# Eight warm-up products on TensorE, and two sums over a weight moved down VectorE's order

## The chip, the cores and the metric

The kernel runs on all 8 cores of one Trainium2 chip. Each core computes 128 of the 1024 tokens of the output; the cores don't talk to each other. The metric is the device time in microseconds of the slowest core, as the median of several runs. Engines are named as in the profile: PE (TensorE), PEld (its weight loads), DVE (VectorE), ACT (ScalarE), POOL (GpSimd) and SP (SyncE, which issues most loads).

## The reference, cut to what matters

One decoder layer in float32, batch 4, 256 tokens of width 256. Three blocks, each with a residual and a layer norm: a state-space block (Mamba), an attention that mixes channels with a context, and a feed-forward block with quantized weights.

```python
proj = einsum('blh,eh->bel', x, Win);  hs, gate = proj[:, :512], proj[:, 512:]
hs = silu(conv4(hs, Wconv) + bconv)                  # causal, four taps, per channel
ssm_p = einsum('bdl,pd->blp', hs, Wx)                # 128 of dt_in, 16 of B, 16 of C
dt = softplus(dt_in @ Wdt.T + bdt)
h_t = exp(A * dt_t) * h_(t-1) + dt_t * B_t * hs_t    # 512 channels x 16 states
y_t = sum_n h_t[n] * C_t[n]
x = layernorm(x + ((y + hs * D) * silu(gate)) @ Wout.T)
x = layernorm(x + attention(x, ctx))
# w -> round(w / mean|w|) clipped to -1..1, times mean|w|; activations to 8 bits
x = layernorm(x + bitlinear(silu(bitlinear(x, W1)), W2))
```

What the change touches serves two lines of it: the warm-up products compute nothing that is used, and the moved sums are parts of mean|w| of W1.

## The kernel before

A core holds 256 positions (T): 128 tokens of its own and the 128 before them, since the recurrence runs along them. The 512 channels of hs are four chunks of 128 partitions, c = 0 to 3. The 16 states are taken in pairs, so that the recurrence is 4 x 8 = 32 steps, each one scan on VectorE over 2 x 256 elements (`scan_states`, L1016).

There is no scheduler. Each engine runs its own list in the order in which it is written, and semaphores tie them together. An instruction that waits holds up all behind it on its engine.

Before the first scan comes a prologue, which the change is about. SyncE issues the loads in a fixed order: xT, vec, win3, ident, win1, win2, wx, wbc, wdt, then w1 (1 MB) and more (L276; `win` is the part of Win for hs, a chunk each, and win0 is issued by ScalarE). TensorE runs `warm_up` (L317): products of a tile of ones, 128x128 by 128x128, into the bank that later takes bc, where they are overwritten. Then `proj` for c = 0, 3, 1, 2 (L325), each when its win has landed: two float32 products, which the trace shows as four records (a float32 product leaves two). ScalarE makes the first tap and the silu of each chunk (L624, L633), VectorE the other three taps of chunks 0, 1 and 2 (L915), GpSimd those of chunk 3. For each chunk, in the order 0, 1, 3, 2, TensorE adds one product to xdt (L343, `wx`) and one to bc (L352, `wbc`). When the fourth is in, VectorE copies xdt to dtin (L935) and bc to SBUF (L946). From dtin comes dt: TensorE (L389), softplus on ScalarE (L652), then the decays (L713). From bc come Bt, by a transposition (L361, L950), and the rows of C and B, which SyncE stores to HBM and reads back as broadcasts (L293 to L301). u is dt times hs (L974), and uT its transpose (L978). The scan's input terms are products of uT with diagonal matrices of B (`diag_B`, L956 by VectorE for the first pair, L840 by GpSimd for pairs 1 to 6), on TensorE (L450). The result h is multiplied by C on GpSimd (`apply_c`, L866) and summed over states on TensorE (L470).

The mean of |W1| needs four sums, one per quarter of w1 (`abs_w1(i)`, L968, 128x512 to 128x1). The first waits for the load of w1. Sums 2 and 3 stand between scans (slots 2 and 4), and the mean is taken at slot 11.

Of the kernel before, what the change touches and what calls it, by code (L numbers as in the profile page):

```python
# [93 lines left out]
HIGH_PAIRS = 7  # L94
PIECES = 4

WARM_UP = 3
FILL = {"acc": 14, "up": 13}


def decoder_layer(nc, xT_d, win_d, vec_d, ident_d, wx_d, wing_d, wbc_d, wdt_d, ctxT_d, wqk_d, wnat_d, woutT_d,
                  w1_d, w2_d, c_d, b_d, out_d):
    with ExitStack() as ctx:
# [135 lines left out]
        def read(name):  # L239
            return bank_read[BANK[name]]  # L240

        def bank(name):
            return banks[BANK[name]][:, :]

        def wait_full(eng, name):
            eng.wait_ge(full(name), TURN[name] + 1)

        def wait_read(eng, name):
            eng.wait_ge(read(name), TURN[name] + 1)
# [13 lines left out]
        def piece(tile, i):  # L263
            size = tile.shape[1] // PIECES
            return slice(i * size, (i + 1) * size)
# [46 lines left out]
        def _(pe):  # L312
            def warm_up():

                pe.wait_ge(ones_ready, 1)
                for _ in range(WARM_UP):
                    nc.tensor.matmul(bank("bc")[:, 0:P], ones[:, 0:P], ones[:, 0:P], start=True, stop=True)  # L317
# [580 lines left out]
        def _(dve):  # L898
# [21 lines left out]
            def earlier_taps(*chunks):  # L920

                for j in range(1, K):
                    for c in chunks:
                        a = earlier_tap(c, j)
                        if j < K - 1:
                            a.then_inc(taps_done[c], 1)
                        else:
                            a.then_inc(read(f"proj{c}"), 1)
                    if j < K - 1:
                        for c in chunks:  # L930
                            dve.wait_ge(taps_done[c], j)

            def read_xdt():
                wait_full(dve, "xdt")
                nc.vector.tensor_copy(dtin[:, :], bank("xdt")[:, 0:T]).then_inc(read("xdt"), 1)  # L935

            def gate_silu():
                dve.wait_ge(gtanh_ready, 1)
                nc.vector.scalar_tensor_tensor(out=g2[:, :], in0=gth[:, :], scalar=1.0, in1=bank("gate"), op0=ALU.add,
                                               op1=ALU.mult).then_inc(read("gate"), 1)  # L940

            def read_bc():
                wait_full(dve, "bc")

                dve.wait_ge(mask_ready, 1)
                nc.vector.tensor_tensor(bc[:, :], bank("bc")[0:BC_ROWS, 0:T], bc_mask[:, :], ALU.mult).then_inc(read("bc"), 1)  # L946

            def read_bcT():
                wait_full(dve, "bcT")
                nc.vector.tensor_copy(Bt[:, :, :], bank("bcT")[:, 0:2 * BC_ROWS].rearrange("p (h r) -> p h r", h=2)[:, :, B_ROW:B_ROW + N]  # L950
                                      ).then_inc(read("bcT"), 1)
                wait_read(dve, "bcT")

            def first_B_diagonals(half):
                for n in range(2):
                    a = nc.vector.tensor_scalar(diag_B[:, half, n, :], ident[:, :], Bt[:, half, n:n + 1], None, ALU.mult)  # L956
                a.then_inc(diag_low_ready, 1)
# [7 lines left out]
            def abs_w1(i):  # L965
                if i == 0:
                    dve.wait_ge(ld["w1"], 16)
                nc.vector.tensor_reduce(wsum[:, i:i + 1], w1f[:, piece(w1f, i)], AX.X, ALU.add,  # L968
                                        apply_absolute_value=True).then_inc(wabs_ready[0], 1)

            def dt_times_hs(c):

                wait_dt(dve, c)
                nc.vector.tensor_tensor(u[:, c, :], dt[:, c, :], hs[:, c, :], ALU.mult).then_inc(u_ready[c], 1)  # L974

            def read_uT0():
                wait_full(dve, "uT0")
                nc.vector.tensor_copy(uT[:, 0, :, :].rearrange("p h d -> p (h d)"),  # L978
                                      bank("uT0")[:, 0:T]).then_inc(read("uT0"), 1)

            def energy_max():
                wait_full(dve, "energy")
                link(nc.vector.tensor_reduce(smax[:, :], bank("energy").rearrange("p (t n) -> p t n", t=HK), AX.X, ALU.max))
                nc.vector.tensor_scalar(nmax[:, :], smax[:, :], -1.0, None, ALU.mult).then_inc(nmax_ready, 1)

            def inverse_sum():
                wait_read(dve, "energy")
                link(nc.vector.reciprocal(srec[:, :], ssum[:, :]))
                for t in range(HK):
                    a = nc.vector.tensor_scalar(diag_srec[:, t, :], ident[:, :], srec[:, t:t + 1], None, ALU.mult)  # L990
                a.then_inc(diag_srec_ready, 1)

            def weight_mean(i):
                name, lo, hi = f"wsum{i + 1}", i * PIECES, (i + 1) * PIECES
                one = slice(i, i + 1)
                wait_full(dve, name)
                nc.vector.tensor_reduce(wtotal[:, one], bank(name)[:, lo:hi], AX.X, ALU.add).then_inc(read(name), 1)
                wait_read(dve, name)
                link(nc.vector.tensor_scalar(wmean[:, one], wtotal[:, one], 1.0 / (H * F), EPS, ALU.mult, ALU.max))
                nc.vector.reciprocal(winv[:, one], wmean[:, one]).then_inc(winv_ready, 1)  # L1000
                dve.wait_ge(winv_ready, i + 1)

            def scan_states(step):
                if step in PE_STEPS:
                    dve.wait_ge(input_ready, PE_STEPS.index(step) + 1)
                    terms = inputs(step)
                else:
                    turn = POOL_STEPS.index(step)
                    dve.wait_ge(ub_ready, turn + 1)
                    terms = ub[:, turn % 2, :, :].rearrange("p j t -> p (j t)")  # L1010
                dve.wait_ge(decay_ready, step + 1)
                if step == 0:
                    dve.wait_ge(tiles_ready, 1)
                if step >= H_RING:
                    dve.wait_ge(hc_ready, step - H_RING + 1)
                nc.vector.tensor_tensor_scan(h[:, step % H_RING, :, :].rearrange("p j t -> p (j t)"),  # L1016
                                             decay[:, step % DECAY_RING, :, :].rearrange("p j t -> p (j t)"), terms,
                                             0.0, ALU.mult, ALU.add).then_inc(h_ready, 1)
# [13 lines left out]
            def last_apply_c():  # L1032

                dve.wait_ge(h_ready, STEPS)
                dve.wait_ge(y_summed, STEPS - HC_RING)
                n = chunk(STEPS - 1)[1]
                nc.vector.tensor_tensor(hc[:, (STEPS - 1) % HC_RING, :, :], h[:, (STEPS - 1) % H_RING, :, M:T], Cb[:, n:n + 2, :],
                                        ALU.mult).then_inc(last_hc_ready, 1)
# [68 lines left out]
            earlier_taps(0)  # L1107
            earlier_taps(1)
            earlier_taps(2)
            abs_w1(0)  # L1110
            abs_w1(1)
            read_xdt()
            read_bc()
            read_bcT()
            dt_times_hs(0)
            first_B_diagonals(0)
            read_uT0()
            first_B_diagonals(1)
            for s in SLOTS:
                if 0 <= s - 1 < STEPS:  # L1120
                    scan_states(s - 1)
                if s == STEPS:
                    last_apply_c()
                if s == DVE_AT["energy"]:
                    energy_max()
                if s == DVE_AT["g2"]:
                    gate_silu()
                if s == DVE_AT["ssum"]:
                    inverse_sum()
                if s == DVE_AT["w1_mean"]:  # L1130
                    weight_mean(0)
                if s == DVE_AT["w2_mean"]:
                    weight_mean(1)
                if s in DVE_AT["u"]:
                    dt_times_hs(DVE_AT["u"][s])
                if s == DVE_AT["qk"]:
                    read_qk()
                if s in DVE_AT["w1_abs"]:
                    abs_w1(DVE_AT["w1_abs"][s])
                if s == DVE_AT["vT"]:  # L1140
                    read_vT()
                if s in DVE_AT["z"]:
                    apply_gate(DVE_AT["z"][s])
# [53 lines left out]
```

## Time and profile before

| | us |
|---|---|
| median of 3 runs | 88.27 (88.0 to 88.37) |
| profiled execution | 87.84 |
| its span, slowest core (2) | 86.0 |
| spans of the other cores | 84.5 to 85.6 |

The span runs from a core's first to its last instruction; the device time of the same execution is 1.84 us longer. Over the span PE is busy for 80%, DVE for 74%, ACT for 70%. These are averages over a prologue of some 20 us, 32 scans from 20.8 to 67.8 us, in which DVE is busy without a break, and a tail. The views named below are of the slowest core unless another is named.

### The profile page before, as it was taken

What the parts mean: (1) busy time and instruction counts of PE and PEld (TensorE: products, weight loads), DVE (VectorE), ACT (ScalarE), POOL (GpSimd) and SP (SyncE); (2) the same over time, 40 slices, a digit from 0 to 9 for tenths busy, and PEclk for the clock granted to TensorE, in tenths of its full rate; (3) what the DMA queues carried; (4) which work ended last, traced back from release to release, by engine and by line L of the source; (5) the groups of instructions that cost most, each with busy time, mean ns of one, the idle gap of its engine ahead of it and who ended that gap; (6) DMA issues with size and microseconds to landing.
All of it is one profiled execution on the core that took longest, in us unless ns stands there. A gap on an engine that the chain in (4) does not pass through costs nothing.

```text
span 86.0 us, 1158 instructions; the slowest of 8 cores (84.5 to 86.0 us)
## 1 busy us (share of the span) xinstructions
PE 69.0 (80%) x348; PEld 50.1 (58%) x349; DVE 64.0 (74%) x109; ACT 60.2 (70%) x127; POOL 43.0 (50%) x65
## 2 busy tenths in 40 slices
PE   4369869786999976929999999999998869698700
PEld 4155723334876755819888899687886644143400
DVE  1013393856896999999999999999999729749360
ACT  4164757179999978999949999999996066153200
POOL 2010895006999974363778365998689004000020
PEclk9999999999999999999999999999999999999975
DMA  0778998101899970000000000000000000000001
GB/s 15 239 109 234 297 327 282 59 5 30 84 380 294 355 270 0 0 4 0 0 0 0 4 0 8 0 0 0 0 0 0 0 0 0 0 0 0 0 0 61
DMA packets 3209, 6.57 MB, mean 76 GB/s; under 512 B 498, under 2 KB 1924, under 8 KB 2948
## 3 DMA queue, kind: packets, MB, share of 16 engines
q1 hardware_dynamic: 3060, 6.38, 25.0%
q10 hardware_dynamic: 144, 0.13, 0.5%
q8 instruction: 2, 0.03, 0.2%
q14 instruction: 3, 0.02, 0.1%
HBM read 6.37 MB, written 0.14 MB: 76 GB/s over the span
## 4 chain that ended last, share of the span: by engine, by line
PE 23%; issue 22%; POOL 16%; DVE 14%; DMA 12%; ACT 5%; SPq 4%; POOLq 1%; ACTq 0%
POOL hc L866 12%; DMA w1f<-in_w 12%; PE bank L450 10%; SPq L276 4%; DVE h L1016 4%; PE bank L470 3%; POOL ub L854 2%; PE bank L333 2%; PE bank L389 2%; DVE u L974 2%; ACT L757 1%; POOL diag_B L840 1%; ACT decay L713 1%; PE bank L508 1%; PE bank L424 1%
## 5 line engine op out<-in xcount | busy, mean ns | idle before, releaser
L1016 DVE TENSOR_TENSOR_SCAN h<-decay,bank 128x512 f32<-128x512 f32 x28 | 32.6, 1203 | 2.0 <-PE bank L450 1.9
L866 POOL TENSOR_TENSOR hc<-h,Cb 128x256 f32<-128x256 f32 x31 | 24.3, 795 | 11.5 <-DVE h L1016 11.5
L450 PE MATMUL bank<-diag_B,uT 128*128 128x256 f32 x112 | 29.1, 384 | 1.1 <-DVE uT L978 0.5
L713 ACT ACTIVATE decay<-dt,negA 128x255 f32<-128x255 f32 x64 | 28.1, 499 | 0.0
L450 PEld LDWEIGHTS bank<-diag_B,uT 128*128 128x128 f32 x112 | 19.4, 190 | 4.2 <-POOL diag_B L840 1.0
L470 PE MATMUL bank<-ident,hc 128*128 128x128 f32 x64 | 12.1, 276 | 0.7 <-POOL hc L866 0.5
L470 PEld LDWEIGHTS bank<-ident,hc 128*128 128x128 f32 x64 | 8.3, 141 | 4.0 <-POOL hc L866 1.7
L840 POOL TENSOR_TENSOR diag_B<-ident,Bt 128x512 f32<-128x512 f32 x6 | 6.0, 1042 | 6.0 <-DVE diag_B L956 6.0
L325 PE MATMUL bank<-xT,win 128*128 128x256 f32 x16 | 5.4, 495 | 2.8 <-DMA win<-in_win 2.8
L325 PEld LDWEIGHTS bank<-xT,win 128*128 128x128 f32 x16 | 3.9, 256 | 4.2 <-DMA xT<-in_xT 2.5
L479 PE MATMUL bank<-w1q,identb 128*128 128x512 bf16 x26 | 5.9, 379 | 0.1
L1016 DVE TENSOR_TENSOR_SCAN h<-decay,ub 128x512 f32<-128x512 f32 x4 | 5.8, 1450 | 0.0
L915 DVE SCALAR_TENSOR_TENSOR conv<-bank,vec,conv 128x255 f32<-128x255 f32 (+2 forms) x9 | 4.2, 480 | 1.6 <-ACT conv L624 1.4
L854 POOL TENSOR_TENSOR ub<-u,Bb 128x512 f32<-128x512 f32 x4 | 5.1, 1278 | 0.0
L479 PEld LDWEIGHTS bank<-w1q,identb 128*128 128x128 bf16 x27 | 2.6, 98 | 3.1
L719 ACT ACTIVATE zT<-bank 128x128 f32<-128x128 f32 x4 | 1.1, 272 | 4.7 <-PE bank L499 4.7
L881 POOL TENSOR_TENSOR rstd<-vareps,mhalf 128x1 f32<-128x1 f32 x2 | 1.1, 554 | 5.3 <-DVE vareps L1099 5.3
L968 DVE TENSOR_REDUCE wsum<-w1f 128x1 f32<-128x512 f32 x4 | 2.6, 670 | 1.5 <-DMA w1f<-in_w 1.5
L909 DVE TENSOR_SCALAR negA<-negA 128x64 f32<-128x64 f32 x1 | 0.3, 292 | 4.3 <-ACT negA L745 4.3
L343 PE MATMUL bank<-hs,wx 128*128 128x256 f32 x8 | 2.7, 418 | 0.8 <-ACT hs L633 0.8
L871 POOL TENSOR_TENSOR std<-vareps,phalf 128x1 f32<-128x1 f32 x1 | 0.6, 566 | 5.5 <-DVE vareps L1048 5.5
L652 ACT ACTIVATE dt<-bank,vec 128x256 f32<-128x256 f32 x4 | 1.7, 471 | 2.2 <-PE bank L389 2.2
(135 smaller groups left out, 107.2 us busy)
## 6 DMA issues: line engine op xcount, KB each, us to landing
w1f<-in_w SPq DMA_DIRECT2D x1, 1024.0 KB, 10.2
w2f<-in_w SPq DMA_DIRECT2D x1, 1024.0 KB, 10.8
Cb<-c_rows SPq DMA_DIRECT2D x1, 768.0 KB, 7.5
wing<-in_wing SPq DMA_DIRECT2D x1, 512.0 KB, 11.0
win<-in_win SPq DMA_DIRECT2D x3, 128.0 KB, 6.2
woutT<-in_woutT SPq DMA_DIRECT2D x1, 384.0 KB, 9.8
xT<-in_xT SPq DMA_DIRECT2D x1, 256.0 KB, 4.0
wx<-in_wx SPq DMA_DIRECT2D x1, 256.0 KB, 6.6
```

The costliest lines, as they stand in the source:

```text
L276: sp.dma_start(dst, src).then_inc(ld[name], 16)
L325: mm = nc.tensor.matmul(bank(name)[:, 0:T], win[:, c, k, :], xT[:, k, :], start=(k == 0), stop=(k == HK - 1))
L343: mm = nc.tensor.matmul(bank("xdt")[:, 0:T], wx[:, ORDER[i], :], hs[:, ORDER[i], :], start=(i == 0), stop=(i == DC - 1))
L450: mm = nc.tensor.matmul(inputs(step).rearrange("p (j t) -> p j t", j=2)[:, :, half * M:(half + 1) * M], uT[:, c, half, :], diag_B[:, half, ...
L470: mm = nc.tensor.matmul(bank(f"y{c}")[:, 0:P], hc[:, step % HC_RING, j, :], ident[:, :], is_transpose=True, start=False, stop=(n + j == N ...
L479: nc.tensor.matmul(bank("q2T1"), identb[:, :], w1q[:, 0, 0:512], start=True, stop=True)
L713: a = nc.scalar.activation(decay[:, step % DECAY_RING, j, 1:T], dt[:, c, 1:T], ACT.Exp, scale=negA[:, i:i + 1])
L840: nc.gpsimd.tensor_tensor(diag_B[:, :, n, :], ident[:, :].unsqueeze(1).unsqueeze(1).to_broadcast([P, 2, 2, P]), Bt[:, :, n].unsqueeze(3).t ...
L854: nc.gpsimd.tensor_tensor(ub[:, turn % 2, :, :], u[:, c, :].unsqueeze(1).to_broadcast([P, 2, T]), Bb[:, POOL_PAIRS.index(n // 2), :, :], A ...
L866: nc.gpsimd.tensor_tensor(hc[:, step % HC_RING, :, :], h[:, step % H_RING, :, M:T], Cb[:, n:n + 2, :], ALU.mult).then_inc(hc_ready, 1)
L915: return nc.vector.scalar_tensor_tensor(out=conv[:, c, j:T], in0=bank(f"proj{c}")[:, 0:T - j], scalar=vec[:, V_CONV + c * K + K - 1 - j:V_ ...
L1016: nc.vector.tensor_tensor_scan(h[:, step % H_RING, :, :].rearrange("p j t -> p (j t)"), decay[:, step % DECAY_RING, :, :].rearrange("p j t ...
```

## The change

Two edits. `WARM_UP` becomes 8: eight products of ones in place of three. And the calls `abs_w1(0)` and `abs_w1(1)` leave their place ahead of `read_xdt()`: the first now stands between `read_bc()` and `read_bcT()`, the second behind `first_B_diagonals(1)`, ahead of the loop of scans.

```diff
-WARM_UP = 3
+WARM_UP = 8
...
             earlier_taps(2)
-            abs_w1(0)
-            abs_w1(1)
             read_xdt()
             read_bc()
+            abs_w1(0)
             read_bcT()
             dt_times_hs(0)
             first_B_diagonals(0)
             read_uT0()
             first_B_diagonals(1)
+            abs_w1(1)
             for s in SLOTS:
```

On VectorE, from the last taps to the first scans, the built programs differ so:

```order
 L915 SCALAR_TENSOR_TENSOR conv<-bank,vec,conv 128x253
-L968 TENSOR_REDUCE wsum<-w1f 128x1 x2
 L935 COPY dtin<-bank 128x256
 L946 TENSOR_TENSOR bc<-bank,bc_mask 48x256
+L968 TENSOR_REDUCE wsum<-w1f 128x1
 L950 COPY Bt<-bank 128x32
 L974 TENSOR_TENSOR u<-dt,hs 128x256
...
 L978 COPY uT<-bank 128x256
 L956 TENSOR_SCALAR diag_B<-ident,Bt 128x128 x2
+L968 TENSOR_REDUCE wsum<-w1f 128x1
 L1016 SCALAR_TENSOR_TENSOR h<-decay,bank 128x512 x2
```

The pair of sums that stood ahead of the copy dtin is now one sum behind bc and one ahead of the first scan; nothing else moved.

On TensorE, at the head of the program:

```order
 L311 UNCONDITIONAL_BRANCH
-L317 MATMUL bank<-ones 128x128 x3
+L317 MATMUL bank<-ones 128x128 x8
 L325 MATMUL bank<-xT,win 128x256 x8
 L343 MATMUL bank<-hs,wx 128x256
```

Five products were put ahead of the projections; ScalarE, GpSimd and SyncE have the same rows as before.

## Rows read from the trace of the kernel before

**Rows 1.** The page: the chain that ended last, shares of the span by line

```profile
POOL hc L866 12%; DMA w1f<-in_w 12%; PE bank L450 10%; SPq L276 4%; DVE h L1016 4%; PE bank L470 3%; POOL ub L854 2%; PE bank L333 2%; PE bank L389 2%; DVE u L974 2%; ACT L757 1%; POOL diag_B L840 1%; ACT decay L713 1%; PE bank L508 1%; PE bank L424 1%
```

**Rows 2.** Spans of the cores: us from first to last instruction, mean granted clock

```profile
core 2: 86.0 us, clock 0.982
...
core 5: 84.5 us, clock 0.990
```

**Rows 3.** Timeline, VectorE, core 2: start, us, what, xcount, [idle before <-releaser]

```profile
15.19 1.28 DVE L968 TENSOR_REDUCE wsum<-w1f 128x1 f32<-128x512 f32 x2 [1.48 <-DMA w1f<-in_w]
16.39 0.41 DVE L935 COPY dtin<-bank 128x256 f32<-128x256 f32 x1
16.71 0.41 DVE L946 TENSOR_TENSOR bc<-bank,bc_mask 48x256 f32<-48x256 f32 x1
17.91 0.19 DVE L950 COPY Bt<-bank 128x32 f32<-128x32 f32 x1 [0.79 <-PE bank L361]
18.23 0.43 DVE L974 TENSOR_TENSOR u<-dt,hs 128x256 f32<-128x256 f32 x1
...
19.53 0.47 DVE L956 TENSOR_SCALAR diag_B<-ident,Bt 128x128 f32<-128x128 f32 x2
20.84 1.22 DVE L1016 TENSOR_TENSOR_SCAN h<-decay,bank 128x512 f32<-128x512 f32 x1 [0.83 <-PE bank L450]
```

**Rows 4.** Timelines, VectorE: dtin of core 0, dtin and first scan of core 5

```profile
15.92 0.42 DVE L935 COPY dtin<-bank 128x256 f32<-128x256 f32 x1 [0.46 <-PE bank L343]
...
14.88 0.42 DVE L935 COPY dtin<-bank 128x256 f32<-128x256 f32 x1
19.34 1.22 DVE L1016 TENSOR_TENSOR_SCAN h<-decay,bank 128x512 f32<-128x512 f32 x1 [0.83 <-PE bank L450]
```

**Rows 5.** Timeline, TensorE, core 2

```profile
1.18 1.65 PE L317 MATMUL bank<-ones 128*128 128x128 f32 x6 [1.18 <-DVE ones L907]
5.04 3.37 PE L325 MATMUL bank<-xT,win 128*128 128x256 f32 x8 [2.21 <-DMA win<-in_win]
9.01 1.99 PE L325 MATMUL bank<-xT,win 128*128 128x256 f32 x8 [0.60 <-DMA win<-in_win]
...
15.17 0.70 PE L343 MATMUL bank<-hs,wx 128*128 128x256 f32 x2
15.80 0.63 PE L352 MATMUL bank<-hs,wbc 128*48 128x256 f32 x2
```

**Rows 6.** Cores 5, 0: PE, PEld, DVE, ACT, POOL busy (x) in a stretch; core 5's last wx

```profile
7.90:9.00 1.10, 1.10 (x7) 0.96 (x6) 0.70 (x2) 0.89 (x3) 0.43 (x1) 1.00 1.00 328
...
7.90:9.00 1.10, 1.10 (x4) 0.91 (x3) 0.94 (x2) 0.53 (x2) 0.07 (x1) 1.00 1.32 303
...
14.14 0.70 PE L343 MATMUL bank<-hs,wx 128*128 128x256 f32 x2
```

**Rows 7.** DMA issue of win1 (KB, us to landing) on cores 2, 5 and 7

```profile
win<-in_win SPq DMA_DIRECT2D x1, 128.0 KB, 6.4
...
win<-in_win SPq DMA_DIRECT2D x1, 128.0 KB, 4.6
...
win<-in_win SPq DMA_DIRECT2D x1, 128.0 KB, 6.3
```

**Rows 8.** Core 2: GpSimd's and SyncE's timeline, and the first broadcast's us to landing

```profile
20.09 6.04 POOL L840 TENSOR_TENSOR diag_B<-ident,Bt 128x512 f32<-128x512 f32 x6 [5.97 <-DVE diag_B L956]
26.09 2.79 POOL L866 TENSOR_TENSOR hc<-h,Cb 128x256 f32<-128x256 f32 x4
...
18.55 0.82 SPq L298 DMA_DIRECT2D Cb<-c_rows  x2
...
Cb<-c_rows SPq DMA_DIRECT2D x1, 256.0 KB, 6.2
```

**Rows 9.** Core 2, stretches: PE, PEld, DVE, ACT, POOL busy (x), granted clock, DMA

```profile
79.50:82.98 3.48, 1.59 (x16) 0.92 (x13) 1.89 (x7) 0.58 (x1) 0.07 (x1) 1.00 0.00 0
82.98:86.00 3.02, 0.00 (x0) 0.00 (x0) 0.41 (x1) 0.00 (x0) 0.49 (x1) 0.50 0.12 43
```

## The prediction

> **What bounds the kernel now.** I read the page's chain of waits first [rows 1], then the spans of the cores [rows 2], then the timeline of VectorE from the last taps to the first scan on the slowest core, 2 [rows 3], and the same stretch on cores 0 and 5 [rows 4]. The chain starts with 10.2 us of loading w1 (12% of the span), although w1 is not multiplied until the end. The timeline says why: VectorE reads w1 before it reads xdt, in order, and the first of the two sums waited 1.48 us for the load [rows 3]. From the copy dtin on, everything is rigid: on core 2 the first scan starts 20.84 - 16.39 = 4.45 us after it, on core 5 19.34 - 14.88 = 4.46 [rows 3, 4]. From the first scan to the end of the span it is 86.0 - 20.84 = 65.16 on core 2 and 84.5 - 19.34 = 65.16 on core 5 [rows 2 to 4]. So a core's span is the start of dtin plus 69.6 us, and the time is that of the core that reads xdt last. The whole question is when dtin starts, on the worst core.
>
> Four things can hold dtin back. (a) w1: 15.19 on core 2, then two sums, dtin at 16.39, which is 1.20 later. (b) The products behind xdt. On core 2 the last wx product ends at 15.17 + 0.70 = 15.87 [rows 5], so dtin could have begun at about 15.91 (on core 0, where VectorE waited for it, it began at 15.92 [rows 4]) and lost 0.48. On core 5 nothing was lost: product to 14.14 + 0.70 = 14.84 [rows 6], dtin at 14.88. (c) TensorE's pace. Core 2's first eight projection records take 3.37 us, 0.42 each, and its second eight 1.99, 0.25 each [rows 5]: the lower and the higher level of 1.2 and 2.4 GHz. In the stretch 7.90:9.00 core 5 starts or runs seven records and core 0 four [rows 6]: core 5 had risen and core 0 had not. Core 5 had xdt at 14.84, core 0 a microsecond later. (d) The load of win1. On core 2 it was issued at 2.56 and took 6.4, on core 5 4.6 [rows 7]: 8.96 against 7.16. TensorE on core 2 waited for it 0.60 us and went on at 9.01, already at the higher level [rows 5]. From there to the end of the wx products is 15.87 - 9.01 = 6.86 us of product, tap, silu and products again, with nothing in it that the edit shortens.
>
> **The change part by part.** First the sums. They leave the place ahead of xdt, where they cost core 2 0.48 us. The first goes behind the read of bc. With dtin at 15.91 the read of bc starts when its products end, 15.80 + 0.63 = 16.43 [rows 5], and ends at 16.47 + 0.41 = 16.88. The sum costs 1.28 / 2 = 0.64 to 0.66 us, hence 17.5. The next instruction, Bt, stood at 17.91, 0.79 us idle behind bc [rows 3]; it waits for a transposition behind dt's first product, and that starts 0.48 earlier, so Bt could start at about 17.43. The sum ends there within 0.1 us, and u, which waits for dt and stood at 18.23, is due at 17.75, while Bt, started at 17.5, ends at 17.69. Bt's place is covered, with 0.06 us to spare. Cost taken: nothing; bounds 0 and 0.1 us. That cover is gone if w1 lands after bc is read: it landed before 15.19 on core 2, against 16.88 as the new need, 1.7 us of room.
>
> The second sum goes behind the second pair of diagonals and ahead of the first scan. VectorE finished the diagonals at 19.53 + 0.47 = 20.00 and sat 0.83 us idle until the scan's terms came [rows 3]. A sum of 0.64 to 0.66 us fits, with 0.17 us over. The diagonals' signal, on which GpSimd waits to start its own at 20.09 [rows 8], is given before the sum. Cost taken: nothing; bounds 0 and 0.1 us. Behind this instruction stands the whole chain of scans, so any overrun would count in full, and the two sums overrun together by at most 0.2 us. The mean of w1 is wanted only at slot 11, so nobody waits for the sums themselves.
>
> What comes later moves along. The C rows are stored behind the read of bc, which now starts 16.71 - 16.47 = 0.24 us earlier, while their reader moves by 0.48. Their first broadcast was issued at 18.55 and took 6.2, so it was there at 24.75; GpSimd begins with them at 26.09 [rows 8]. Room 1.3 us, then 1.1. Nothing turns late.
>
> Then the warm-up. The three products leave six records in 1.65 us, which start at 1.18 and end at 2.83 [rows 5]. Four of those steps must be about 0.21 and the first and last 0.4, since 1.65 for six mean 0.275. Five products more are ten records at 0.21 to 0.275 at the lower level: 2.1 to 2.8 us, and half of it if the level rises on the way. They end at about 5.0 (4.0 to 5.6). They lie in TensorE's wait for win0, 2.21 us on core 2 [rows 5], whose projection started at 5.04. Delay there: none taken, 0 to 0.5 us as bounds, and even 0.5 would be given back by a higher level in the eight records behind it (8 x (0.42 - 0.25) = 1.4 us). What it buys is that TensorE works without a gap from 1.18 on and so rises earlier than now. The gain is real on cores like 0, where xdt could come at 14.84 as on core 5, 1.04 us sooner. On core 2 it is nothing, for there (d) rules: win1 lands at 8.96 and the products behind it ran at the higher level already.
>
> The clock rose before 7.90 on core 5 and after 9.00 on core 0, in one execution with the same first six records. By the Trainium skill (TensorE: Matmul & The Clock Gate, Part 1: The HAM clock gate) the gate's timing is free-running and isn't tied to the kernel's start, so that the point of rise differs from run to run. By that rule the longer warm-up moves the rise by a different amount on each core; the trace's two cores agree, and the sum for core 2 is the same with it or without.
>
> **The sum.** Worst core now: dtin 16.39. After: core 2 at 15.91 by (d); cores like 0 and 5 at 14.9 or less; core 7, whose win1 also took long (6.3, landed 8.86 [rows 7]), at 15.8. So the slowest core is again 2, with 15.91 + 69.6 = 85.5, a gain of 0.48 us. The profiled execution took 87.84 us at a span of 86.0, 1.84 around it; it becomes 87.84 - 0.48 = 87.36. The three timed runs are 0.43 higher by their median; I take the gain off that: 88.27 - 0.48 = 87.79, say 87.8.
>
> **The rivals.**
> Likeliest (0.50): as summed, a gain of 0.3 to 0.9, 87.4 to 88.0. The size is the distance between w1's landing plus 1.2 and win1's landing plus 6.9, over the cores, and it moves from run to run: 0.48 here.
>
> Nearly no change (0.20): the slow core of a timed run is one whose win1 is later still, as on core 7, where the product ended at 8.86 + 6.9 = 15.77, 0.1 before the sums. Gain 0 to 0.3, 88.0 to 88.3. For it: two of the three cores whose landing I work out have win1 near 8.9. Against it: the worst core of this execution was held by w1.
>
> A larger gain (0.15): in most runs win1 lands early on all cores, and all are like core 5: dtin at 14.88 instead of 16.39, 1.51 us. Gain 0.9 to 1.5, 86.8 to 87.4. Against it, win1's 6.4 and 6.3 us on two cores.
>
> Slower (0.10): TensorE falls back to the lower level. If the eight first projections run at 0.25 us, they end at 5.0 + 2.0 = 7.0 and TensorE then waits until 9.01 for win1, 2.0 us in place of 0.60. At the trace's end this core's TensorE was busy for 1.59 of 3.48 us and the granted clock of the stretch after it is 0.50 [rows 9], so a thin stretch is enough to lose it. Price: win1's four records at 0.42 instead of half that, 0.85 us, net 88.27 - 0.48 + 0.85 = 88.64; if the fall lasts through the three rounds of four records, some 1.2 us each now (15.17 to 16.43 less the last one's run-out [rows 5]), which at 4 x 0.42 = 1.7 cost 0.5 more each, 90.2. It decides from the third record at the lower level on (0.48 / 0.21 = 2.3), and only on a core whose win1 is late. By the Trainium skill (same page, HAM oscillation — how this bites in real kernels) a wait for a transfer between bursts of products can send the array back to its lower clock; that is this rival, and it would make the added products useless on just the cores that wait.
>
> The change doesn't fit (0.05): Bt or the first scan is late behind a sum, 0.1 each, or w1 lands after bc; gain cut to 0 or a loss of 0.3, 88.1 to 88.6.
>
> That the warm-up doesn't raise the clock earlier is no rival in time: cores like 0 would keep dtin at 15.92, beside core 2's 15.91, and the sum stands.
>
> **How the numbers follow.** A measurement of this kernel tells 0.5% (0.44 us) from no change, so faster means under 87.83 and slower over 88.71. The forecast sits at that edge: of its 0.50 I give 0.38 to below 87.83 and 0.12 to within. Faster: 0.38 + 0.15 = 0.53. Within: 0.12 + 0.20 + 0.04 of the misfit + 0.02 of the clock = 0.38. Slower: 0.08 of the clock + 0.01 = 0.09. The range leaves out the clock rival above 88.6 and the lower half of the larger gain: 87.0 to 88.6.
>
> **What would show it.** Right: dtin directly behind the last wx product on every core, w1's sum between bc and Bt without idle time, a second one in the 0.83 us before the first scan, the first scan still 4.45 us behind dtin and the end 65.2 behind the scan. The slowest core should be one with a late win1. Projection records of 0.25 us or less well before 7.4 on all cores would show the warm-up at work. Wrong: a first scan more than 4.6 us behind dtin (the sums are in the way), projection records of 0.42 behind a wait for win1 (the clock fell), or a slowest core whose win1 was early (something else holds xdt).

## The result and the profile after

| | before | after |
|---|---|---|
| median of 20 runs, us | 88.27 (87.43 to 89.18) | 87.10 (86.44 to 89.84) |
| profiled execution, us | 87.84 | 87.22 |
| span of its slowest core, us | 86.0 (core 2) | 85.3 (core 6) |
| spans of the other cores, us | 84.5 to 85.6 | 83.4 to 84.7 |

The ratio after to before is 0.9876, with a 95% interval of 0.9845 to 0.9907: 1.09 us off 88.27 (0.82 to 1.37). It is faster, as forecast, by more than twice the 0.48 us of the sum. Ratios here and below are formed from undisturbed runs alone, so they need not equal the quotient of two medians.

The page's chain of waits after the change, to hold against [rows 1]:

```profile
POOL hc L866 13%; PE bank L450 10%; DMA win<-in_win 7%; DVE h L1016 4%; PE bank L470 3%; PE bank L343 2%; POOL ub L854 2%; PE bank L333 2%; PE bank L352 2%; SPq L276 2%; PE bank L389 2%; DVE u L974 2%; DVE conv L915 2%; ACT L757 2%; PE bank L325 1%
```

The 12% for the load of w1f are gone. In their place stand 7% for the load of win and then work: projections (L325), taps (L915), the products with wx and wbc (L343, L352). VectorE on the slowest core, 6, in the stretch of [rows 3]:

```profile
15.68 0.42 DVE L935 COPY dtin<-bank 128x256 f32<-128x256 f32 x1 [2.20 <-PE bank L343]
16.24 0.41 DVE L946 TENSOR_TENSOR bc<-bank,bc_mask 48x256 f32<-48x256 f32 x1
16.58 0.67 DVE L968 TENSOR_REDUCE wsum<-w1f 128x1 f32<-128x512 f32 x1
17.21 0.19 DVE L950 COPY Bt<-bank 128x32 f32<-128x32 f32 x1
17.54 0.42 DVE L974 TENSOR_TENSOR u<-dt,hs 128x256 f32<-128x256 f32 x1
...
18.83 0.47 DVE L956 TENSOR_SCALAR diag_B<-ident,Bt 128x128 f32<-128x128 f32 x2
19.22 0.68 DVE L968 TENSOR_REDUCE wsum<-w1f 128x1 f32<-128x512 f32 x1
20.14 1.22 DVE L1016 TENSOR_TENSOR_SCAN h<-decay,bank 128x512 f32<-128x512 f32 x1 [0.24 <-PE bank L450]
```

Both sums sit in what was idle time. The idle time ahead of Bt (0.79 us before) is filled exactly, and of the 0.83 us ahead of the first scan 0.24 are left. u stands 1.86 us behind dtin (1.84 before), the first scan 4.46 behind it (4.45 before). The sums cost nothing where they stand now.

TensorE's head on the same core, to hold against [rows 5]:

```profile
1.18 3.78 PE L317 MATMUL bank<-ones 128*128 128x128 f32 x16 [1.18 <-DVE ones L907]
4.81 2.93 PE L325 MATMUL bank<-xT,win 128*128 128x256 f32 x8
8.77 2.00 PE L325 MATMUL bank<-xT,win 128*128 128x256 f32 x8 [1.03 <-DMA win<-in_win]
...
14.94 0.70 PE L343 MATMUL bank<-hs,wx 128*128 128x256 f32 x2
```

The warm-up ends at 4.96 (forecast 5.0) and the projections follow without idle time. Eight of them take 2.93 us, where core 2 took 3.37 before. TensorE then waits 1.03 us for win1, which was issued at 2.57 and took 6.2 us, and goes on at the higher level. The last wx product ends at 15.64, dtin starts at 15.68. Core 0 is the other extreme:

```profile
4.78 2.83 PE L325 MATMUL bank<-xT,win 128*128 128x256 f32 x12
8.41 1.13 PE L325 MATMUL bank<-xT,win 128*128 128x256 f32 x4 [0.81 <-DMA win<-in_win]
```

At the higher level eight records in a row take 2.00 us and four take 1.13 (the lines behind win1's landing), so twelve would take about 2.87. Core 0 took 2.83: it was at the higher level from its first projection on. On core 6 eight took 2.93, and a slow record (0.42) costs 0.21 more than a fast one, so four or five were slow and it rose at about 6.7. The other six lie between, core 4 beside core 0 (eight in 1.97). Before, core 0 hadn't risen at 9.0 [rows 6].

### The profile page after: what moved, and what is told of

Its sections match the earlier page's. It is cut to its first block, busy times and chain, and to the rows that moved or that the text cites. A ratio compares the mean times of both kernels' runs of the same rounds, so it can differ in the third digit from the quotient of the medians.

```text
span 85.3 us, 1178 instructions; the slowest of 8 cores (83.4 to 85.3 us)
## 1 busy us (share of the span) xinstructions
PE 70.6 (83%) x358; PEld 51.9 (61%) x359; DVE 64.1 (75%) x109; ACT 60.1 (70%) x127; POOL 43.0 (50%) x65
## 4 chain that ended last, share of the span: by engine, by line
PE 29%; issue 21%; POOL 16%; DVE 14%; DMA 7%; ACT 6%; SPq 2%; POOLq 1%; ACTq 0%
POOL hc L866 13%; PE bank L450 10%; DMA win<-in_win 7%; DVE h L1016 4%; PE bank L470 3%; PE bank L343 2%; POOL ub L854 2%; PE bank L333 2%; PE bank L352 2%; SPq L276 2%; PE bank L389 2%; DVE u L974 2%; DVE conv L915 2%; ACT L757 2%; PE bank L325 1%
## 5 line engine op out<-in xcount | busy, mean ns | idle before, releaser
L915 DVE SCALAR_TENSOR_TENSOR conv<-bank,vec,conv 128x255 f32<-128x255 f32 (+2 forms) x9 | 4.2, 481 | 2.8 <-ACT conv L624 2.6
L325 PE MATMUL bank<-xT,win 128*128 128x256 f32 x16 | 4.9, 462 | 1.0 <-DMA win<-in_win 1.0
L325 PEld LDWEIGHTS bank<-xT,win 128*128 128x128 f32 x16 | 3.6, 236 | 2.1 <-DMA win<-in_win 1.4
L317 PE MATMUL bank<-ones 128*128 128x128 f32 x16 | 3.8, 431 | 1.2 <-DVE ones L907 1.2
L317 PEld LDWEIGHTS bank<-ones 128*128 128x128 f32 x16 | 3.5, 330 | 1.2 <-DVE ones L907 1.2
L343 PE MATMUL bank<-hs,wx 128*128 128x256 f32 x8 | 2.7, 418 | 0.8 <-ACT hs L633 0.8
```

Source lines behind the costliest of these rows:

```text
L325: mm = nc.tensor.matmul(bank(name)[:, 0:T], win[:, c, k, :], xT[:, k, :], start=(k == 0), stop=(k == HK - 1))
L343: mm = nc.tensor.matmul(bank("xdt")[:, 0:T], wx[:, ORDER[i], :], hs[:, ORDER[i], :], start=(i == 0), stop=(i == DC - 1))
L915: return nc.vector.scalar_tensor_tensor(out=conv[:, c, j:T], in0=bank(f"proj{c}")[:, 0:T - j], scalar=vec[:, V_CONV + c * K + K - 1 - j:V_ ...
```

## The experiments

Each is compared with the kernel before, run on the same chip; the chips are not the same for all. Where nothing else is said, the diff is against the changed kernel. Beside the ratio I read one number from the profiled execution: the start of dtin on each of the 8 cores, as mean, earliest and latest.

| kernel | start of dtin, us: mean (earliest to latest) | ratio (95%) |
|---|---|---|
| before | 15.75 (14.88 to 16.39) | 1 |
| warm-up alone | 15.16 (14.61 to 15.72) | 0.996 (0.993 to 0.999) |
| sums alone | 15.51 (15.06 to 16.21) | 1.000 (0.996 to 1.003) |
| both (after) | 14.77 (14.33 to 15.68) | 0.988 (0.985 to 0.991) |
| both, again | 14.67 (14.01 to 15.13) | 0.991 (0.987 to 0.995) |
| both, warm-up of 5 | 15.76 (15.07 to 16.29) | 0.992 (0.988 to 0.997) |
| both, warm-up of 12 | 15.36 (14.83 to 16.18) | 0.990 (0.983 to 0.996) |
| both, win1 from ScalarE | 15.14 (14.38 to 15.66) | 0.990 (0.986 to 0.994) |
| both, win1 late | 17.51 (16.69 to 19.68) | 1.025 (1.020 to 1.031) |
| both sums behind bc | 15.11 (14.47 to 16.02) | 0.989 (0.983 to 0.994) |
| both, u of chunk 1 earlier | 14.99 (14.31 to 16.14) | 0.969 (0.965 to 0.974) |
| before, u of chunk 1 earlier | 15.94 (15.20 to 17.12) | 0.991 (0.986 to 0.997) |
| both, GpSimd's lead cut | 15.20 (14.62 to 16.52) | one execution |

Up to dtin, five of these kernels have the same work in the same order as the changed one: it, its repetition, both sums behind bc, u earlier, lead cut. Their means go from 14.67 to 15.20, so a mean within that stretch says nothing of an edit.

The theory: dtin waits for the later of two things, w1 with its sums and the products behind xdt; the warm-up moves one, the moved sums take away the other. The rivals: one of the two edits does it all, or the late landing of win1 is the whole of what is left.

**The warm-up alone.**

```diff
             earlier_taps(2)
+            abs_w1(0)
+            abs_w1(1)
             read_xdt()
             read_bc()
-            abs_w1(0)
...
-            abs_w1(1)
```

> Eight warm-up products, the two sums of w1 left ahead of the read of xdt. Theory of two limits in a row: dtin starts at the later of (w1's landing + 1.2 us) and (end of xdt's products), so the added products alone buy little: in the profile of before w1 held the slowest core at 16.39, and w1 still lands at about 15. The gap ahead of dtin on the slowest core is 1.2 us of sums behind a wait for w1. Ratio to before 0.995 to 1.0. Rival, that the warm-up brings the gain and the sums are a detail: 0.988 to 0.990, the whole gain of the change.

0.9962 (0.9931 to 0.9994). VectorE on its slowest core, 0:

```profile
14.53 1.28 DVE L968 TENSOR_REDUCE wsum<-w1f 128x1 f32<-128x512 f32 x2 [1.35 <-DMA w1f<-in_w]
15.72 0.41 DVE L935 COPY dtin<-bank 128x256 f32<-128x256 f32 x1
```

The last wx product of this core had ended at 14.64 + 0.70 = 15.34, but dtin starts at 15.72, 1.19 behind w1. What the warm-up gives, w1 takes back, and not on this core alone: on six of the eight, dtin stands 0.09 to 0.76 us behind the last wx product, where VectorE, when it waits for that product, starts 0.04 behind it. On core 6 of this execution TensorE was at a granted 0.50 from about 19 us on, after waits of 0.76, 0.21 and 0.52 us between its few products from 15.4 to 18.9, and its first scan came 5.39 behind dtin; so the stretch behind dtin isn't quite rigid.

**The sums alone.**

```diff
-WARM_UP = 8
+WARM_UP = 3
```

> Three warm-up products, the two sums moved. Theory of two limits: the slowest core is then held by TensorE's lower clock or a late win1, with xdt at 15.8 to 16.1, a span of 85.5 to 85.7: ratio 0.993 to 0.997 to before, and together with the warm-up alone less than the whole change gives. Rival, that the sums bring it all: 0.988 to 0.990. Both theories of additive parts want the two single ratios to multiply to 0.988.

0.9998 (0.9964 to 1.0032), less than expected. TensorE and VectorE on its slowest core, 4:

```profile
4.98 6.33 PE L325 MATMUL bank<-xT,win 128*128 128x256 f32 x15 [2.15 <-DMA win<-in_win]
...
16.21 0.42 DVE L935 COPY dtin<-bank 128x256 f32<-128x256 f32 x1 [2.20 <-PE bank L343]
```

Fifteen records at 0.42 us: the lower level through all projections, in which any wait for win1 is hidden. dtin on the slowest core is nearly as late as w1 had made it (16.39), and on all eight cores it stands 0.03 to 0.04 us behind the last wx product. So the rows show two limits side by side, of which the later one counts. The ratios say the same, less sharply: 0.9962 x 0.9998 = 0.996, and together they give 0.988.

**The changed kernel again**, beside these two.

> The changed kernel, on the same chip as its two halves: 0.985 to 0.990 of before. The first scan 4.46 us behind dtin on every core.

0.9909 (0.9871 to 0.9948). On this one chip the product of the halves, 0.996, and the whole, 0.991, differ by about their uncertainty; it is with the 0.988 above, from more runs, that the gap is clear. No core had win1 late here, and none had dtin after 15.13. The slowest core, 6, had dtin at 15.12 and lost its time later: its span, 86.5 us, ends 66.9 us behind the first scan, with the products u of chunks 1 and 2 at 0.87 and 1.52 us. So dtin plus 69.6 isn't a core's span in every execution.

**win1 ahead of its turn**, issued by ScalarE behind win0.

```diff
-            load("win1", win[:, 1, :, :], win_d[:, 1, :, :])
...
             nc.scalar.dma_start(win[:, 0, :, :], win_d[:, 0, :, :]).then_inc(ld["win0"], 16)
+            nc.scalar.dma_start(win[:, 1, :, :], win_d[:, 1, :, :]).then_inc(ld["win1"], 16)
```

> The changed kernel with the load of win1 issued by ScalarE behind that of win0, in place of SyncE's fifth load. Theory that a late win1 is what still holds the slowest core: win1 lands before 6.5 us on all cores, no core's dtin is later than 15.1, the slowest span is at most 84.9 and the ratio to before 0.980 to 0.985. Rival, that the loads share the same transfer engines: xT, win0, vec or win2 land later by what win1 gains (0.3 to 0.6 us), all projections start later, and the ratio stays at 0.987 or rises.

0.99 (0.9857 to 0.9944), and not the gain expected. TensorE on the slowest core, 7 (its line numbers are one lower):

```profile
5.39 4.63 PE L324 MATMUL bank<-xT,win 128*128 128x256 f32 x16 [0.44 <-DMA win<-in_win]
```

No record waits for win1 any more, but the first projection starts at 5.39 instead of 4.75 to 4.81: the two loads that ScalarE issues took 4.6 us on this core, and xT 4.3. Whether win1's new place made them late isn't shown: with win1 in its usual place the first projection started at 5.22 in the repetition. Nor is a late head all of it. On core 5 no record waits for a load, and dtin came at 14.89 all the same:

```profile
4.75 4.79 PE L324 MATMUL bank<-xT,win 128*128 128x256 f32 x16
```

Sixteen records in 4.79 us, against 3.80 on core 2 of the repetition, were mostly slow. So an early win1 brought no gain that the ratio shows (0.990 against 0.991); how much of that the head took and how much late rises of the clock did stays open.

**win1 late**, to see whether TensorE falls back while it waits (the rival at 0.10).

```diff
-            load("win1", win[:, 1, :, :], win_d[:, 1, :, :])
             load("win2", win[:, 2, :, :], win_d[:, 2, :, :])
             load("wx", wx[:, :, :], wx_d)
             load("wbc", wbc[:, :, :], wbc_d)
+            load("win1", win[:, 1, :, :], win_d[:, 1, :, :])
```

> The changed kernel with win1 issued behind wbc, two places later on SyncE's queue, so that it lands at 9.5 to 10.5 us on every core and TensorE stands idle for about 3 us behind the first two projections. Theory that only the landing counts: dtin stands 6.95 us behind win1's landing, at 16.5 to 17.5, span 86.1 to 87.1, ratio to before 1.00 to 1.015, with records of about 0.25 us behind the wait. Rival, that the idle stretch takes TensorE back to its lower level: records of 0.42 us behind the wait on some cores, the clock record at 0.50 somewhere before 20 us, dtin 1 to 2.4 us later there, ratio 1.02 or more.

1.0253 (1.0197 to 1.0310). TensorE on core 4, the slowest, and one stretch of it (us, PE busy, PEld, DVE, ACT, POOL, granted clock, DMA share, GB/s):

```profile
4.75 2.71 PE L325 MATMUL bank<-xT,win 128*128 128x256 f32 x8
10.94 3.78 PE L325 MATMUL bank<-xT,win 128*128 128x256 f32 x8 [3.48 <-DMA win<-in_win]
...
10.94:16.50 5.56, 5.56 (x12) 3.43 (x12) 2.52 (x6) 1.74 (x4) 2.13 (x6) 0.50 0.74 234
```

and TensorE on core 3:

```profile
9.78 1.99 PE L325 MATMUL bank<-xT,win 128*128 128x256 f32 x8 [2.86 <-DMA win<-in_win]
```

Core 4 had been at the higher level (eight records in 2.71 us), waited 3.48, and did the next eight at 0.47 each, at the granted 0.50; its dtin came at 19.68. Core 3 waited 2.86 and went on at 0.25; its dtin came at 16.69. Four of the eight cores fell, and on them dtin stands 7.6 to 8.7 us behind the end of the wait, on the others 6.9, so a fall cost 0.7 to 1.8 us. The mechanism is real, and in the changed kernel's profile it doesn't act: there core 6 waits 1.03 us and keeps its level. The wait's length alone doesn't decide: core 0 fell with 2.05 us, core 6 kept its level with 3.39. By the Trainium skill (TensorE: Matmul & The Clock Gate, HAM oscillation — how this bites in real kernels) a transfer wait between bursts makes the array throttle again; core 4 agrees with its 3.48 us, core 3 with 2.86 kept its level.

**Both sums behind bc**, to see whether the place of the second one matters.

```diff
             read_bc()
             abs_w1(0)
+            abs_w1(1)
             read_bcT()
...
             first_B_diagonals(1)
-            abs_w1(1)
```

> The changed kernel with both sums between bc and Bt. Theory that the gap ahead of Bt takes one sum and no more: Bt 0.60 later, u behind it 0.45 to 0.55 later than 1.86 us behind dtin, first scan 4.9 to 5.0 us behind dtin in place of 4.46, ratio to before 0.992 to 0.996. Rival, that Bt isn't on the path because the chain of dt is longer: still 4.46 and 0.987 to 0.991.

0.9887 (0.9833 to 0.9941), a larger gain than expected. VectorE on core 6, the slowest:

```profile
16.02 0.42 DVE L935 COPY dtin<-bank 128x256 f32<-128x256 f32 x1 [2.20 <-PE bank L343]
...
16.93 1.26 DVE L968 TENSOR_REDUCE wsum<-w1f 128x1 f32<-128x512 f32 x2
18.11 0.17 DVE L950 COPY Bt<-bank 128x32 f32<-128x32 f32 x1
18.32 0.43 DVE L974 TENSOR_TENSOR u<-dt,hs 128x256 f32<-128x256 f32 x1
...
20.92 1.22 DVE L1016 TENSOR_TENSOR_SCAN h<-decay,bank 128x512 f32<-128x512 f32 x1 [0.83 <-PE bank L450]
```

u stands 2.30 us behind dtin and the first scan 4.90, with 0.83 idle ahead of it. On seven of the eight cores it is 4.90 or 4.91; on the eighth, core 1, TensorE fell as above and it is 5.61. So one sum is covered there and the second is not, and costs 0.44 us. The trace shows this; the ratio is too coarse for it.

TensorE on this core met the very case of the clock rival, eight fast projections and then a wait of 2 us for a late win1:

```profile
4.98 1.97 PE L325 MATMUL bank<-xT,win 128*128 128x256 f32 x8
9.12 1.99 PE L325 MATMUL bank<-xT,win 128*128 128x256 f32 x8 [2.17 <-DMA win<-in_win]
```

It kept its level and had dtin 6.90 behind the end of the wait.

**A warm-up of five.**

```diff
-WARM_UP = 8
+WARM_UP = 5
```

> The changed kernel with five warm-up products, which end at about 3.7 us, a microsecond ahead of the first projection. Theory that it is the gapless stretch from 1.2 us into the projections that makes TensorE rise early: some cores rise only after 7.4 us as with three, ratio 0.989 to 0.996. Rival, that a few more products are enough: all cores rise before 7.4 us, ratio 0.985 to 0.990.

0.9924 (0.9881 to 0.9968). TensorE on core 2, the slowest:

```profile
1.18 2.50 PE L317 MATMUL bank<-ones 128*128 128x128 f32 x10 [1.18 <-DVE ones L907]
4.89 6.27 PE L325 MATMUL bank<-xT,win 128*128 128x256 f32 x16 [1.21 <-DMA win<-in_win]
```

Ten records end at 3.68, 1.21 us pass without work, and sixteen records take 0.39 each. The mean dtin is 15.76, no better than with three products (15.51). So ten records ahead of the projections did nothing that six hadn't done, and sixteen did. Whether it is their number that counts or that they leave no gap, no run separates, and a gap alone doesn't decide. Two cores with eight products had one, because win0 was late, core 0 with the warm-up alone and core 7 with GpSimd's lead cut:

```profile
5.55 3.70 PE L325 MATMUL bank<-xT,win 128*128 128x256 f32 x16 [0.96 <-DMA win<-in_win]
...
5.72 5.89 PE L325 MATMUL bank<-xT,win 128*128 128x256 f32 x16 [0.77 <-DMA win<-in_win]
```

The first, with the longer gap, was at the higher level, the second at the lower for most of its records. The ratio lies between those of three and of eight, and its interval leaves either open.

**A warm-up of twelve.**

```diff
-WARM_UP = 8
+WARM_UP = 12
```

> The changed kernel with twelve warm-up products, which end at about 6.5 us at the lower level and at 5.5 to 6 where TensorE rises on the way. Theory that the added products are free only as long as they lie in the wait for win0 (to about 4.8 us): the first projection starts up to 1.5 us later, dtin 0.3 to 0.8 us later on cores with an early win1, ratio to before 0.990 to 1.000. Rival, that more work raises the clock still earlier and pays for itself: 0.987 or less.

0.9895 (0.9834 to 0.9957). TensorE on core 0, the slowest:

```profile
1.18 5.49 PE L317 MATMUL bank<-ones 128*128 128x128 f32 x24 [1.18 <-DVE ones L907]
6.46 4.08 PE L325 MATMUL bank<-xT,win 128*128 128x256 f32 x16
```

The products of ones now stand in the way: the first projection starts at 6.46, 1.65 later than on core 6 after, and dtin at 16.18. On average dtin is at 15.36, 0.2 to 0.7 later than in the five executions with eight products and the sums moved, which the ratio doesn't resolve.

**u of chunk 1 one slot earlier.** Behind the first scan something moved too: on core 1 of the changed kernel the span ends 83.4 - 19.22 = 64.2 behind it, not 65.2. Core 0 after, VectorE and GpSimd:

```profile
25.99 1.22 DVE L1016 TENSOR_TENSOR_SCAN h<-decay,bank 128x512 f32<-128x512 f32 x1 [0.76 <-PE bank L450]
27.12 1.51 DVE L974 TENSOR_TENSOR u<-dt,hs 128x256 f32<-128x256 f32 x1
...
27.08 1.28 POOL L854 TENSOR_TENSOR ub<-u,Bb 128x512 f32<-128x512 f32 x1
```

and core 1:

```profile
27.26 0.40 DVE L974 TENSOR_TENSOR u<-dt,hs 128x256 f32<-128x256 f32 x1
...
27.26 1.55 POOL L854 TENSOR_TENSOR ub<-u,Bb 128x512 f32<-128x512 f32 x1
```

On core 0 u starts 0.04 us behind GpSimd's product and takes 1.51; on core 1 it takes 0.40, and GpSimd's takes longer. The slot before has 0.76 us of idle time (VectorE has such gaps between the first scans, before the change too), so u could stand there.

```diff
-DVE_AT = {"u": {5: 1, 6: 2, 7: 3}, ...
+DVE_AT = {"u": {4: 1, 6: 2, 7: 3}, ...
```

> The changed kernel with the product u of chunk 1 on VectorE one slot earlier, behind scan 3 in place of scan 4. In the changed kernel's trace it starts 0.04 us after GpSimd's first ub and takes 1.51 us (0.39 to 0.40 on the other chunks, and 0.40 on core 1, where it came first and the span behind the first scan was 64.2 in place of 65.2). Theory that it waits for GpSimd's instruction and that this is on the path: in slot 4 it lies in 0.76 us of idle time, scans 4 and 5 follow each other directly, the span behind the first scan is 64.0 to 64.4 on all cores, ratio to before 0.972 to 0.980. Rival, that it waits for GpSimd wherever it stands, or that the chain is held by ScalarE's decays or by the broadcasts anyway: 65.0 or more and a ratio of 0.986 or more.

0.9692 (0.9647 to 0.9737), 86.18 us: faster than the kernel before by 3.1%, where the change alone gave 1.2%. Core 0, VectorE:

```profile
24.52 0.77 DVE L974 TENSOR_TENSOR u<-dt,hs 128x256 f32<-128x256 f32 x1
25.21 0.67 DVE L968 TENSOR_REDUCE wsum<-w1f 128x1 f32<-128x512 f32 x1
25.94 2.33 DVE L1016 TENSOR_TENSOR_SCAN h<-decay,bank 128x512 f32<-128x512 f32 x2
```

The 0.76 idle are filled, the 1.51 are gone, and the span ends 64.0 to 64.3 behind the first scan on all eight cores, 1.1 us sooner than before. Even here u takes 0.77 and not 0.40, beside GpSimd's first products with C.

**The same in the kernel before**, so with its three products and early sums.

> The kernel before (three warm-up products, sums ahead of xdt) with u of chunk 1 in slot 4. Theory that this gain lies behind the first scan and is independent of the change: the span behind the first scan is 64.0 to 64.4, ratio to before 0.984 to 0.990, and times the change's 0.988 it gives the 0.969 of both. Rival, that it pays only with the change, whose earlier chain brought VectorE and GpSimd together: 0.995 or more.

0.9913 (0.9857 to 0.9969): somewhat less than expected. The span ends 64.0 to 64.2 behind the first scan here too, so this gain doesn't depend on the change. In time the rows' 1.1 us are 1.2%; the ratios say 0.9% here and 1.9% on top of the change (0.9692 against 0.9876), and 0.9913 x 0.9876 = 0.979 isn't the 0.969 of both. Not all of these were measured on one chip, and what makes up the rest isn't shown. One core had dtin at 17.12: its win0 was late (first projection 5.88) and its sixteen records took 6.74 us, 0.42 each, the lower level.

**GpSimd's lead cut**, one profiled execution and no ratio: the other way to keep u and GpSimd's product apart.

```diff
-POOL_LEAD = 3
+POOL_LEAD = 2
```

> The changed kernel with GpSimd's ub made two steps ahead in place of three, so that it stands behind hc of step 4 on GpSimd. Theory that the engine that comes first holds the other, for products of two SBUF operands: VectorE's u of chunk 1 comes first and takes 0.4 us, ub falls on the u of chunk 2, which takes over 1 us in its place, and the span behind the first scan stays within 0.5 us of 65.2. Rival, that u of chunk 1 is slow for a reason of its own (its place or its operands): 1.5 us again, and 0.4 for chunk 2.

u of chunk 1 takes 0.40 here and u of chunk 2 takes 1.05 in its place, as expected, but the span ends 66.1 behind the first scan, 0.9 later, against the expectation. Core 3, VectorE and GpSimd:

```profile
43.64 1.66 DVE L1016 TENSOR_TENSOR_SCAN h<-decay,ub 128x512 f32<-128x512 f32 x1
...
42.26 1.27 POOL L854 TENSOR_TENSOR ub<-u,Bb 128x512 f32<-128x512 f32 x1
43.49 3.02 POOL L866 TENSOR_TENSOR hc<-h,Cb 128x256 f32<-128x256 f32 x3
```

GpSimd makes this ub at 42.26 instead of 40.40 on the same core of the changed kernel, right ahead of the scan that reads it. Its next products with C then start 0.15 us ahead of that scan, and the scan takes 1.66 instead of 1.20; the next such scan takes 1.67 instead of 1.20. One collision was traded for three. Their durations don't add up to the 0.9 us, and the rest wasn't traced.

## Why the prediction was right, and where it was not

**The frame held.** dtin stands 0.04 us behind the last wx product on every core. The first scan comes 4.45 to 4.47 behind dtin on all eight, and the span ends 65.2 to 65.4 behind the scan on seven. The slowest core of the profiled execution is one with a late win1: TensorE went on at 8.77, dtin at 15.68 is 6.91 behind it, where the sum had 6.9. In the repetition the slowest core had an early win1 and lost its time behind the first scan, which the frame didn't foresee.

**The sums.** Their covers held as worked out: 0.24 us over ahead of the first scan where 0.17 was forecast. Both sums behind bc would have cost 0.44. The first C broadcast, issued at 18.08, took 6.3 and was there at 24.4; GpSimd begins at 25.39, which leaves 1.0 of room (forecast 1.1).

**The warm-up's end** was right, 4.96, and all cores rose before 7.4, as the forecast wanted, core 6 last, at about 6.7. The delay, taken as nothing with 0.5 us as its bound, was nothing on cores 0, 2, 4 and 6, where win0 landed at 4.6 to 4.7. On the other four it landed at 4.0 to 4.5 and the first projection still started at 4.75. As it starts 0.14 us behind win0's landing where it waits for it (core 2 before: landed at 4.90, start at 5.04), they were held 0.1 to 0.6 us. None of them is the slowest core. Twelve products show what more delay looks like.

**The clock rival** fell in the changed kernel, rightly at a low chance: core 6 waited 1.03 us, not the 2.0 of the rival, because its clock rose later than the rival assumed. Where the rival's 2.0 us did occur (both sums behind bc, core 6, 2.17), the level held. With the wait made longer on every core, four cores fell and the time was 2.5% above that of the kernel before.

**The step that failed** is "On core 2 it is nothing, for there (d) rules", with what hangs on it: "That the warm-up doesn't raise the clock earlier is no rival in time ... and the sum stands." By these, the moved sums alone bring the whole gain. The runs say 0.9998 for the sums alone. In the one execution I read, the core held by the level (core 0, 15.92) happened to stand level with the one that win1 held (core 2, which could have had 15.91). That isn't typical. win1 took 6.0 us or more on only 8 of 88 cores (11 profiled executions with its load in its usual place), and in 5 of the 11 on none. With a short warm-up the level holds cores later than 15.9 anyway: 16.21 with the sums alone, 17.12 in the kernel before with u moved.

**The same error at the end of the sum.** The forecast for the profiled execution was 87.36, and it took 87.22. The forecast for the median was 87.8, and it is 87.1: below the band of the sum (87.4 to 88.0) and inside that of the larger gain (86.8 to 87.4), to which the prediction gave 0.15. The stated range, 87.0 to 88.6, holds it only because it took in a part of that rival. The rival's reason, that in most runs win1 is early on all cores, is borne out in 5 of the 11 executions. I had carried the 0.43 us by which the median of before lies over its profiled execution to the other side unchanged. The changed kernel has no such excess: 87.10 against 87.22. That late rises of the clock made this excess fits the table: the mean dtin fell by 0.98 (15.75 to 14.77), while the slowest core of the same two executions gained 0.71. How much of the 0.43 they were isn't shown.

**What is left.** Over the five profiled executions with the same work up to dtin (after, again, both sums behind bc, u moved, lead cut) the latest dtin was 15.68, 15.13, 16.02, 16.14 and 16.52. The three with win1 over 6.0 us are 15.68, 16.02 and 16.14; the 16.52 comes from a late win0, with the first projection at 5.72 after 0.77 us idle, and slow records behind it. So what remains is whichever load of the head is late on one of eight cores. Handing win1 to another queue brought no gain.

## What to carry to other kernels

Two holds on the same instruction work as a maximum: each edit measured alone gave 0.4% and nothing, both gave 1.2% (0.9% beside the single ones on one chip), so price such edits together and over all cores, not against the one core that was latest in one execution. Size a warm-up to end where the first real product can start: here five products that stopped 1.21 us short did no better than three, eight raised the clock earlier, and twelve delayed the work. And compare means over several executions: the same prologue gave 14.67 to 15.20. And look at idle time right next to an instruction that takes longer than its twins: as large a gain as the change itself, 1.1 us in the rows, came from a 0.4 us product that took 1.5.

## What the hardware did that I had not expected

A VectorE product of two SBUF operands (u, 128x256) takes 0.40 us alone and 1.51 when it starts 0.04 us behind a GpSimd product that takes 1.28. When it starts first, GpSimd's product takes 1.55 instead. A scan with both inputs in SBUF shows it too: 1.66 when it starts 0.15 us behind GpSimd's products with C, against 1.20. By the Trainium skill (SBUF — State Buffer, Who interferes with whom) a VectorE instruction with two SBUF inputs contends with GpSimd's reads over one shared pair of ports, and issue order decides who waits; the rows of cores 0 and 1 agree, with 1.51 against 0.40.

The same load of 128 KB, issued at the same point of the same queue, took 3.1 to 6.6 us to land, depending on core and execution. And the granted clock fell to 0.50 on single cores after stretches that were thin but not idle (core 6 with the warm-up alone, after waits of 0.76, 0.21 and 0.52 us).
